# The order of the last multiplications and the returned rows on VectorE in a mixture-of-experts block

## The diff under test

Before, one group of additions stands behind each of the last four multiplications in VectorE's program. Afterwards all six multiplications come first, in the same order, and the four groups of additions follow. The operations, their operands and their waits are the same, and the other engines' programs are untouched.

```diff
--- before.py
+++ after.py
@@ -2380,7 +2380,10 @@
                             scales(dve, PS[:, 6, :])
                         elif b > SCALES_AT + 1 and b % 2 == 0:
                             replace(dve, scratch[:], (b - SCALES_AT - 2) // 2)
-                    def returned(g):
+                    for i in range(FRONT, NSH):
+                        for c in range(NCH):
+                            mult(i, c)
+                    for g in range(TT // 2):
                         dve.wait_ge(S[f"rows{g}"], d[f"rows{g}"] + 16 * TOP2)
                         for k in range(TOP2):
                             if k:
@@ -2388,17 +2391,6 @@
                             for t in (2 * g, 2 * g + 1):
                                 dve.scalar_tensor_tensor(X[:, t, :], spare[k][:, t, :], GK[:, t, k:k + 1], X[:, t, :], ALU.mult, ALU.add
                                                          ).then_inc(S["x_added"], 1)
-
-                    mult(FRONT, 0)
-                    mult(FRONT, 1)
-                    mult(FRONT + 1, 0)
-                    returned(0)
-                    mult(FRONT + 1, 1)
-                    returned(1)
-                    mult(FRONT + 2, 0)
-                    returned(2)
-                    mult(FRONT + 2, 1)
-                    returned(3)
 
                 @block.gpsimd
                 def _(pool):
```

## The computation

```python
def _L2_ffn_ref(hidden_states, router_w, w_gate, w_up, w_down, sh_gate, sh_up, sh_down, sh_gate_w):
    ...
    probs = jax.nn.softmax(logits.astype(jnp.float32), axis=-1)
    top_vals, top_idx = jax.lax.top_k(probs, K)
    top_vals = top_vals / jnp.maximum(top_vals.sum(-1, keepdims=True), 1e-09)
    ...
    y = jnp.einsum('eni,eih->enh', jax.nn.silu(g) * u, w_down)
    routed = jnp.einsum('enh,ne->nh', y, comb)
    shared = jax.nn.silu(h @ sh_gate) * (h @ sh_up) @ sh_down
    sg = jax.nn.sigmoid(h @ sh_gate_w)
    return (routed + sg * shared).reshape(orig)
...
x = x + _L2_ffn_ref(_layernorm(x, axis=-1), ...)
```

## Baseline

| what | us |
|---|---|
| median of 3 runs | 1287.15 (1286.68 to 1288.18) |
| the profiled execution's own time | 1287.15 |
| its span | 1285.4 |
| TensorE matmul busy | 1125.7 (88%) |
| VectorE busy | 817.7 (64%) |
| ScalarE busy | 561.7 (44%) |
| GpSimd busy | 354.4 (28%) |

### Its profile

The page is one execution under the profiler, slowest core; times in us unless marked ns, Lnnn a source line. Parts: engine busy times, 40 slices in busy tenths (PEclk is TensorE's granted clock), DMA queues, the critical chain, the costliest instruction groups (busy, mean ns, idle before and its releaser), DMA issues. The chain is left out here.

```text
span 1285.4 us, 24939 instructions
## 1 busy us (share of the span) xinstructions
PE 1125.7 (88%) x9619; PEld 725.9 (56%) x9634; DVE 817.7 (64%) x2307; ACT 561.7 (44%) x1146; POOL 354.4 (28%) x416
## 2 busy tenths in 40 slices
PE   5888899878999889899999899887788989995898
PEld 3456544457754444456666455567777655662455
DVE  6732477667588434667886676663455486879855
ACT  3767334663525424364544354323222125547453
POOL 2434303100002200044553222045656303541100
PEclk9888899898999899999999999999989999997999
DMA  9000000000050030000000000157777500000001
GB/s 382 14 1 2 1 2 1 1 1 1 1 213 3 1 132 0 1 1 3 3 2 2 1 2 2 34 175 239 246 242 237 184 25 1 3 2 0 1 1 33
DMA packets 23349, 70.52 MB, mean 55 GB/s; under 512 B 3665, under 2 KB 11993, under 8 KB 22464
## 3 DMA queue, kind: packets, MB, share of 16 engines
q1 hardware_dynamic: 18720, 58.56, 12.9%
q0 software_dynamic: 4512, 10.37, 2.6%
HBM read 62.58 MB, written 8.29 MB: 55 GB/s over the span
## 5 line engine op out<-in xcount | busy, mean ns | idle before, releaser
L859 ACT ACTIVATE PT<-PS 128x384 f32<-128x384 f32 (+1 forms) x320 | 153.2, 530 | 185.8 <-PE PS L672 138.3
L792 DVE CUSTOM_DVE_ANT_0 junk<-PS,TRI 128x128 bf16<-128x128 f32 (+1 forms) x384 | 112.6, 353 | 4.0 <-PE PS L653 0.2
L268 PE MATMUL PS<-identb 128*128 128x512 bf16 x420 | 104.6, 388 | 6.4 <-PEq L625 1.8
L653 PE MATMUL PS<-KS,QM 32*128 32x128 f32 (+1 forms) x768 | 86.7, 347 | 7.5 <-DVE QM L826 6.6
L910 POOL TENSOR_TENSOR OD<-OD 128x256 f32<-128x256 f32 x24 | 17.4, 727 | 271.9 <-DVE OD L831 271.9
L831 DVE RECIPROCAL OD<-OD 128x256 f32<-128x256 f32 x40 | 69.9, 1748 | 30.9 <-ACT OD L867 25.9
L900 POOL TENSOR_SCALAR_AFFINE_SELECT PT<-PT 128x512 f32<-128x512 f32 x96 | 61.1, 637 | 102.6 <-ACT PT L859 102.6
L672 PE MATMUL PS<-QM,KS 32*128 32x256 f32 (+1 forms) x768 | 88.5, 347 | 0.0
L653 PEld LDWEIGHTS PS<-KS,QM 32*128 32x128 f32 x768 | 65.5, 184 | 30.3 <-DVE QM L826 16.6
L2141 PE MATMUL PS<-XT,WE 128*128 128x128 f32 x564 | 77.2, 291 | 3.4 <-DMA WE<-w2e_in 3.1
L741 PE MATMUL PS<-PT,CST 128*32 128x256 f32 (+1 forms) x1280 | 75.4, 353 | 0.0
(11 more groups left out here) (377 smaller groups left out, 2667.1 us busy)
## 6 DMA issues: line engine op xcount, KB each, us to landing
WE<-w2e_in SPq DMA_DIRECT2D x47, 576.0 KB
WA<-wl_in SPq DMA_DIRECT2D x1, 5137.0 KB, 15.6
GB<-gate_rows SPq DMA_DIRECT2D x8, 512.0 KB, 8.6
WB<-wb_in SPq DMA_DIRECT2D x1, 3208.0 KB, 19.2
WA<-wa_in SPq DMA_DIRECT2D x1, 2560.0 KB, 14.8
WA<-w2s_in SPq DMA_DIRECT2D x6, 384.0 KB, 15.9
WA<-wa_in SPq DMA_DIRECT2D x1, 1792.0 KB, 15.5
CST<-const_in SPq DMA_DIRECT2D x1, 1277.5 KB, 9.2
```

The costliest lines, as they stand in the source:

```text
L268: pe.matmul(PS[:, bank, :].rearrange("p (a n) -> p a n", a=4), identb[:], identb[:].rearrange("p (a n) -> p a n", a=1).to_broadcast([P, 4, ...
L653: return pe.matmul(PS[:, s, m * T:m * T + n], queries(U, v)[rows, m * P:(m + 1) * P], keys(U, v)[rows, 0:n], start=True, stop=True, skip_g ...
L792: last = dve.tensor_tensor_reduce(junk[:, s, m * P:m * T + P], PS[:, s, m * T:m * T + (m + 1) * P], TRI[:, (1 - m) * P:T], 1.0, NEG, ALU.a ...
L859: act.activation(PT[:, g % 3, st_slot(k), 0:W], PS[:, st_bank(g, k), 0:W], ACT.Exp, scale=scale).then_inc(S["at_exp"], 1)
```

## Timing with the edit

The edit cost 0.61% of the run time.

The changed kernel took 1295.38 us (median of 4 runs, 1290.92 to 1297.59; the profiled execution took 1289.62) against 1286.91 us for the kernel before beside it: 1.0061 times as long (95% interval 1.0032 to 1.0090), 8.5 us more. In a second comparison it took 1294.86 against 1285.51 us, 1.0080 times as long (1.0046 to 1.0114), 9.35 us more. It is slower. The ratios are estimated from the single runs of a comparison, so they differ a little from the quotient of the two medians (1.0066 in the first one).

What follows compares the result with a forecast made beforehand. VectorE and the end of the experts' block bound the kernel: 1037.9 + 14.7 = 1052.6 against 1043.07 us, 9.5 us later. 1287.15 + 9.5 gives 1296.7 us, range 1294.8 to 1298.7.

Steps and rivals of the forecast that it cites:

- the sign: Whole kernel: the changed kernel was predicted slower, with chance 0.97; within 0.2% 0.02, faster 0.01.
- the cause: End of the experts' block: VectorE's last addition sets it, and all sixteen pairs, not four, stand behind the last multiplication.
- the size: End of the experts' block: 1052.6 against 1043.07 us, so the block ends 9.5 us later.
- What was given back: VectorE's last multiplication, released by ScalarE and eight matmuls, ends near 1037.9 instead of 1039.53 us; TensorE finishes 0.6 us sooner.
- the tail behind the last multiplication: VectorE, end of the experts' block: 16 pairs of additions at 0.92 us from start to start, 14.7 us in all.
- that all outside the stage stands still: Rest of the kernel: only the block's 9.5 us is added to 1287.15 us, giving 1296.7 us.
- TensorE's pause: Ahead of the next block: TensorE idles about 11.7 us and comes out at the lower clock level, costing under 1 us.
- The way to the other side: Additions get cheaper without transfers and multiplications around them, next block absorbs most delay: about 1288 us; within 0.2% 0.02.

## Looking back

### Why the sign and the cause were right, and the size and the range weren't

**The cause.** The changed kernel is slower because VectorE's additions of the routed rows no longer run in the gaps in which VectorE waits for TensorE. They take 14.2 us together. Count the stage from the first product of the shared expert's last three slices to the start of the next block. With the additions left out it took 27.98 us; with one of their four groups behind the last multiplication (the kernel before) 30.37, with two 32.40, with all four (the changed kernel) 39.49 us. The prediction said that the block's end is set by VectorE's last addition and that all of these additions would stand behind the last multiplication; both hold. From one group to four, three more groups of 3.54 us stand there (10.62 us), the last multiplication ends 1.51 us earlier, and 10.62 - 1.51 = 9.11 us is the stage's measured 9.12. From one group to two it is 3.54 - 1.52 = 2.02 us, and 2.03 were measured. The 1.51 us also say that the gaps of the kernel before didn't hide the other three groups wholly: they held the last multiplication up by that much.

**What was given back.** The prediction said that TensorE's product before, and no longer the additions, would release the last multiplication. It had that multiplication end at 1037.9 us, 24.9 us after the stage's first matmul at 1012.98; measured were 25.04 us. It had TensorE finish 0.6 us sooner and gain nothing by it. TensorE's last product ended at 28.60 us before and at 27.69 us now, 0.9 us sooner, and TensorE then waited 11.8 us for VectorE. It also said that the returned rows, needed 12 us later, can't add a wait. The first group was needed 12.1 us later and the last 9.1, and VectorE ran through all sixteen pairs without a wait for them.

**The term that was mis-sized: the tail behind the last multiplication.** The prediction took 16 pairs of additions at 0.92 us, 14.7 us. The tail, from the last multiplication's end to the last addition's, measured 39.20 - 25.04 = 14.16 us. The 0.92 us step was read inside a group, where each pair adds to the same rows of X as the pair before and waits for it. From the last pair of a group to the first of the next there is no such wait. The changed kernel's timeline shows both steps (H, CX, RETA and RETB are the four buffers that a group adds from, one pair of additions each):

```profile
1033.16 0.88 DVE L2392 SCALAR_TENSOR_TENSOR X<-RETA,GK,X 128x256 f32<-128x256 f32 x2
1034.08 0.88 DVE L2392 SCALAR_TENSOR_TENSOR X<-RETB,GK,X 128x256 f32<-128x256 f32 x2
1034.87 0.88 DVE L2392 SCALAR_TENSOR_TENSOR X<-H,GK,X 128x256 f32<-128x256 f32 x2
```

RETA to RETB is 0.92 us, RETB to the next H is 0.79. So a group costs 3.54 us and not 3.68, four cost 14.2 and not 14.7, and the forecast of 9.5 us for the stage should have been 9.1.

**The step that failed: that all outside the stage stands still.** The forecast of 1296.7 us added the 9.5 us to one median of three runs, 1287.15 us, and its range of about plus or minus 2 us left hardly any room for the rest of the kernel. The same kernel before took 1279.02 to 1289.26 us in 26 later runs, with a median of 1285.51. That median and the measured stage give 1285.51 + 9.12 = 1294.6 us, below the range of 1294.8 to 1298.7 us. The changed kernel's first four runs spread from 1290.92 to 1297.59, so two medians of few runs put the change at 8.5 and at 9.35 us, and the first ratio's interval reaches from 4.1 to 11.6 us on 1286.91. The range's lower edge, 1294.8 us, asked for at least 7.65 us over 1287.15. The median of the four runs, 1295.38 us, lies inside the range; the ratio 1.0061 puts the time at 1.0061 x 1286.91 = 1294.76 us, just below its edge. On which side of the edge a comparison of so few runs comes out is chance; that the forecast lay high and its range was too narrow is not. The traces show where a good part of the spread arises: the first attention stage, whose program is the same in all kernels tried, took 118.0 to 123.6 us in seven traces. The two shortest, both 118.0 us, had a granted clock of 0.91; the four that took 122.0 us or more, the kernel before with 123.4 among them, had 0.87. The Trainium skill, "TensorE: Matmul & The Clock Gate", section "What's actually happening", calls the start at the low clock level "run-variable": the same kernel ran different numbers of matmuls at it. That is said of a kernel's start. This stage begins 14.8 us into the span, and the traces agree as far as the different clock of the same stage goes.

**TensorE's pause.** The prediction put under 1 us on the next block's low clock behind the long pause, and in the two traces of the changed kernel it costs nothing. After the 11.8 us pause the clock was 0.51 on average in that block's first 9.6 us in one trace and 0.82 in the other, and the way from the block's start to the table load ahead of its first exponential took 35.85 and 35.86 us. With 51 warming matmuls (their results are not used) behind TensorE's last product, which kept the clock at 1.00, it took 35.85 us too, and in the kernel before 35.87. VectorE's normalisation binds that stretch (9.32 of 9.60 us busy). The low level does cost something where it meets the first projections: with two groups behind the last multiplication those took 3.67 us and not 1.98, and the way took 37.55 us; without the additions it took 37.31 us. That adds up to 1.7 us to runs in which it happens. How often that is was not tried.

**The way to the other side.** The prediction's strongest case for little change was that the next block would absorb the delay. It absorbed none: its way to the table load is the same to 0.02 us, and from its start to the end of the span the kernels took 242.05 us before and 242.03 in both traces of the changed one. Nor did the additions get cheaper without the transfers and multiplications around them: the pairs of the first group follow at 0.90 to 0.92 us in both orders.

### What to carry to other kernels

Additions that run in the gaps of a chain of multiplications and products cost what stands behind the chain's last link and what they hold that link up, so count what is moved behind it, less what the link moves forward, and check that something else doesn't bind the end. Read the step between repeated operations at both kinds of borders, with a wait for the one before and without. Before giving a range, look at how much the stages that aren't touched differ from run to run: here one such stage varied by 5.6 us between traces, more than half of the effect, and two traces alone would have shown 2.5 us for a change that costs 9.

### What the runs showed of the hardware

- A wait of VectorE for its own operation before isn't free. Pairs of additions of 128 x 256 mostly follow each other at 0.92 us where a pair waits for the one before it, and at 0.79 to 0.80 us where it doesn't, 0.12 us less. One addition is recorded with 0.48 us and an unrelated one starts 0.40 us after it, so two pairs without a wait follow at 2 x 0.40 us. With the wait the next pair starts 0.04 us after the second addition of the pair before has ended (0.40 + 0.48 + 0.04 = 0.92). The Trainium skill, "VectorE: DVE Perf Modes", section "The DRAIN you can't avoid", reports that a semaphore after each of eight copies cost nothing extra; for these additions, which wait on each other's result, the measurement here is 0.12 us per pair and decides.
- The length of TensorE's pause didn't say what the clock would cost. The way from the next block's start to the table load ahead of its first exponential took 37.31 us behind a pause of 0.32 us (no additions), 35.85 behind 0.82 (51 warming matmuls), 35.87 behind 1.81 (the kernel before), 37.55 behind 4.75 (two groups behind the last multiplication), 35.86 behind 6.22 (26 warming matmuls), and 35.86 and 35.85 behind 11.83 (the changed kernel). What decided was whether a low clock met the first projections. Behind the 4.75 us the clock was 0.50 at the block's start (1043.8 to 1045.8 us), rose to 1.00, and fell a second time just as the projections began, behind a stretch in which TensorE was busy 1.61 of 4 us. The windows of that kernel:

```profile
1047.80:1049.80 2.00, 1.44 (x8) 0.78 (x8) 1.97 (x7) 0.01 (x1) 0.00 (x0) 1.00 0.00 0
1049.80:1051.80 2.00, 0.91 (x7) 0.68 (x7) 1.93 (x9) 0.78 (x2) 0.00 (x0) 1.00 0.00 0
1051.80:1053.80 2.00, 0.70 (x4) 0.23 (x2) 1.93 (x9) 0.78 (x2) 0.00 (x0) 0.94 0.00 0
1053.80:1055.80 2.00, 2.00 (x3) 0.94 (x4) 0.57 (x2) 0.00 (x0) 0.00 (x0) 0.50 0.00 0
```

  That busy share isn't what tells the traces apart: in the same 4 us of the block the first trace of the changed kernel and the one with 51 warming matmuls had 1.61 us too, and their clock stayed at 1.00 there and in the projections. For the changed kernel:

```profile
1051.87:1053.87 2.00, 0.91 (x7) 0.68 (x7) 1.93 (x9) 0.78 (x2) 0.00 (x0) 1.00 0.00 0
1053.87:1055.87 2.00, 0.70 (x4) 0.24 (x2) 1.93 (x9) 0.78 (x2) 0.00 (x0) 1.00 0.00 0
```

  The kernel before, with the same instructions in that block, had its fall earlier (0.50 from 1048 to 1050 us, its projections start at 1053.12), and it cost nothing. What makes the clock fall at one moment and not at another is left open by these runs.
- A warming matmul (bf16, 128 x 512) took 11.17 / 51 = 0.22 us where 51 of them stood behind TensorE's last product, at a clock of 1.00. The eight of the next block took 3.52 us in the changed kernel, 0.44 each, after its pause, and 1.89 us without one.
